# Attention kernel in two layers: the order of the work ahead of the first unit

## The chip, the cores and the metric

One Trainium2 chip, one of its cores. Times are microseconds of one execution on the device. Five engines work side by side, each through its own instructions in order: PE (TensorE, matmuls and turns), DVE (VectorE), ACT (ScalarE), POOL (GpSimd) and SP (SyncE, which here issues the DMAs from a queue). They meet through semaphores only. A shorter time is better.

## What is computed

x has 4 batches of 1024 tokens of 128 features. The first layer is an attention with 16 heads of 8 features in which only the 204 queries with the largest norm of each batch and head attend, over all 1024 keys; the other rows stay zero. The second layer is an attention with 8 heads of 16 features, in which four groups of tokens use 128, 64, 32 and 16 features. Cut to what matters:

```python
Q, K, V = proj(Wq, bq), proj(Wk, bk), proj(Wv, bv)            # (64, 1024, 8)
_, top_idx = jax.lax.top_k(jnp.linalg.norm(Q, axis=2), 204)
scores = einsum('bud,bld->bul', take(Q, top_idx), K) / 8 ** 0.5
out_full = zeros.at[:, top_idx].set(softmax(scores) @ V)
x = layernorm(x + out_full @ Wo.T + bo)
x = layernorm(x + second_attention(layernorm(x) * norm_w + norm_b) + x)
```

## The kernel before, in words

The program is written engine by engine; each engine's list of instructions is laid out by hand, and semaphores hold it where it needs another's result. It has three stages. Ahead of the units (the segment "first") come constants, the first weights, the projections of all four batches, and the selection of the 204 queries of all 64 heads on DVE. Then come the units of the first layer: 8 in a batch, 32 in all, two heads each. Then 64 units of the second layer, with the projections and norms between.

A unit of the first layer goes like this. POOL gathers its query rows from memory with four indirect DMAs (`gather_rows`). DVE splits them into parts of 16 bits and lays them out (`slot_rows`). PE turns them (`gather`), ACT copies them into `queries` (`copy_queries`). PE computes max scores, eight matmuls into three banks (`max_scores`), and DVE takes the maxima (`maximum`). From the maxima DVE makes the guard (`guard_parts`), PE turns it (`turn_guard`), DVE copies it out (`guard_copy`), and SP stores it into two rows of `queries` behind the 96 rows of parts. Only then do the real scores run (`scores`), ACT's exponentials, the sums over the values (`add_values`), and at the end POOL scatters the unit's rows with four indirect DMAs (`scatter_rows`). Units overlap: the rows of unit u + 2 are prepared during unit u, its max scores too. For the first two units (`AHEAD` = 2) this preparation stands in the segment "first": `first_units` on DVE and on PE.

What the change touches:
- Constants. POOL fills `o2w`, `rows` (the trace calls it att, whose space it shares) and `x1` (x in the trace) with zeros (lines 660 to 662), then makes the identity `ident` and the numbers `lane` (663 to 666), then fills the values `v1_all` and `v2_all` (v_all in the trace) and their columns of ones (667 to 671). DVE fills small constants and `ones_t` (949 to 953), waits for the identity, casts it to 16 bits (955), works out `first_row` from the lane numbers (956 to 962), and reports `c_rdy`, for which ACT, POOL and PE wait. Then it fills the 32 padding rows of `keys` and `queries` with zeros (965, 966).
- Biases. A bias is added by a matmul with three 16-bit parts of it, which `split_biases` makes in seven dependent instructions on DVE (972 to 983). The first two are split when the first weights are there (`w1_in`); PE starts on them (`b_rdy`, line 1231 is the matmul that adds a row of biases). The other six are split at the end of DVE's `first_units`.
- After the first split DVE fills two of the padding rows of `keys` with ones (988, the guard's factor) and the slots of the queries (989). ACT waits at its first values (`c_wide` of 4) for these two and POOL's two columns of ones.
- Start of the projections. PE computes q in eight halves (`first_q`, line 1235), ACT copies each out (856), DVE squares and adds (996, 997). The norms are turned by PE (1424); DVE takes the best eight of each head 26 times (1006 to 1009), and the row numbers (1033) release POOL's gathers.
- One bank, `xbank`, serves the turns of rows, of guards and of outputs in the order of `Segment.__init__`'s list; each use waits until the one before is read (`x_read`).

## Time and profile before

| what | value |
|---|---|
| median of 3 runs | 1077.78 us (1077.23, 1077.78, 1083.58) |
| the profiled execution | 1082.75 us, span 1080.8 us |
| PE busy, share of the span | 835.9 us, 77% |
| DVE busy | 753.1 us, 70% |
| ACT busy | 529.3 us, 49% |
| POOL busy | 397.3 us, 37% |
| mean granted clock of PE | 0.862 of 2.4 GHz |

The span is from the first instruction to the last of the profiled execution. A timeline row gives the start and the duration of an instruction (or of several alike, with their count), the engine, the line, the operation, what is written from what is read, and in brackets how long the engine had been idle before it and who ended that. The granted clock is 1.00 for 2.4 GHz and 0.50 for 1.2 GHz; its record begins at 29.1 us, and stretches ahead of that are shown as 1.00 whatever the clock was.

### The profile page before, as it was taken

Reading aid. Unit: us, or ns where it says so; the run is one execution under the profiler, and the core shown is the slowest. Engines: PE = TensorE matmul, PEld = TensorE weight load, DVE = VectorE, ACT = ScalarE, POOL = GpSimd, SP = SyncE. Lnnn points to the kernel's source line nnn. Section 1 sums busy time; section 2 is a strip of 40 time slices with the busy share of each in tenths; the row PEclk is TensorE's granted clock in tenths of the full one; section 3 lists DMA queues with packets and bytes.
Section 4 is the critical chain, followed back from the end, with each engine's and each line's share of the span. In section 5 each row is a group of like instructions: output and inputs, shape, how many; then the busy total and the mean of one; then the engine's idle time right before and its main releaser. Section 6 shows DMA issues by size and latency. Waiting matters only on the chain.

```text
span 1080.8 us, 25053 instructions
## 1 busy us (share of the span) xinstructions
PE 835.9 (77%) x8548; PEld 390.8 (36%) x8548; DVE 753.1 (70%) x1863; ACT 529.3 (49%) x1084; POOL 397.3 (37%) x354
## 2 busy tenths in 40 slices
PE   3600588877877888657989998889889888999994
PEld 2400133333333333332434444444434444444442
DVE  7895765666665566574876786768678766888771
ACT  1500144434443343533556665575555774666773
POOL 3322547777777775783312400124000060000000
PEclk9955588878887788786989998999899998999996
DMA  5540111222121112204301414112231114121100
GB/s 195 165 178 1 39 37 40 54 56 54 37 64 46 37 41 73 57 20 138 101 21 41 157 42 127 32 41 98 101 100 62 49 32 157 41 100 41 58 24 20
DMA packets 63448, 75.15 MB, mean 70 GB/s; under 512 B 14561, under 2 KB 37616, under 8 KB 63344
## 3 DMA queue, kind: packets, MB, share of 16 engines
q1 hardware_dynamic: 55152, 72.77, 20.5%
q0 software_dynamic: 8192, 1.03, 1.9%
q8 instruction: 61, 1.00, 0.4%
q14 instruction: 43, 0.35, 0.1%
HBM read 31.38 MB, written 29.25 MB: 56 GB/s over the span
## 4 chain that ended last, share of the span: by engine, by line
PE 39%; DVE 9%; POOL 5%; issue 5%; DMA 5%; ACT 4%; SPq 3%; DVEq 0%; ACTq 0%; POOLq 0%
PE vbank L1323 11%; PE sbank L1311 11%; PE mbank L1293 10%; DVE mx_halves L1055 4%; DMA queries<-g_row 3%; PE ybank L1235 2%; POOL attention L731 2%; DMA queries<-q_parts 2%; POOL q_sel L716 2%; PE xbank L1336 2%; DVE stats L1095 1%; PE ybank L1368 1%; ACT probs L782 1%; ACT fin_in L803 1%; SPq L509 1%
## 5 line engine op out<-in xcount | busy, mean ns | idle before, releaser
L1055 DVE TENSOR_REDUCE mx_halves<-mbank 128x1 f32<-128x512 f32 (+1 forms) x768 | 490.8, 684 | 183.9 <-PE mbank L1293 180.2
L782 ACT ACTIVATE probs<-sbank 128x512 f32<-128x512 f32 (+1 forms) x768 | 406.3, 566 | 254.7 <-PE sbank L1311 251.3
L1311 PE MATMUL sbank<-queries,keys 128*128 128x512 bf16 (+1 forms) x768 | 268.1, 399 | 48.2 <-ACT probs L782 27.8
L1323 PE MATMUL vbank<-probs,values 128*32 128x128 f32 (+1 forms) x6144 | 281.8, 290 | 6.0 <-ACT pv_sb L794 6.0
L1293 PE MATMUL mbank<-keys,queries 128*128 128x512 bf16 (+1 forms) x768 | 266.1, 429 | 17.2 <-DVE mx_halves L1055 14.6
L1323 PEld LDWEIGHTS vbank<-probs,values 128*32 128x32 f32 x6144 | 143.8, 114 | 199.9 <-issue 137.1
L731 POOL DMA_INDIRECT attention<-o_sel,indices x128 | 140.5, 1098 | 83.8 <-DVE o_sel L1091 46.7
L716 POOL DMA_INDIRECT q_sel<-q_tokens,indices x128 | 142.2, 1111 | 71.5 <-issue 71.5
L736 POOL TENSOR_TENSOR var<-mv,eps_t 128x8 f32<-128x8 f32 x12 | 2.4, 200 | 435.0 <-DVE mv L1099 435.0
L1293 PEld LDWEIGHTS mbank<-keys,queries 128*128 128x128 bf16 (+1 forms) x768 | 80.1, 115 | 114.1 <-DVE mx_halves L1055 38.8
L1311 PEld LDWEIGHTS sbank<-queries,keys 128*128 128x128 bf16 x768 | 68.7, 104 | 137.9 <-issue 68.9
L1256 PE MATMUL xbank<-ident_b,q_slots 102*96 102x102 bf16 x128 | 14.1, 243 | 84.3 <-DVE q_slots L1047 84.3
L789 ACT ACTIVATE queries<-xbank 96x408 bf16<-96x408 bf16 x32 | 16.2, 506 | 94.2 <-PE xbank L1256 91.4
L1078 DVE RECIPROCAL den<-xbank 128x4 f32<-128x4 f32 (+1 forms) x96 | 16.9, 176 | 56.8 <-PE xbank L1336 56.4
L1256 PEld LDWEIGHTS xbank<-ident_b,q_slots 102*96 102x96 bf16 x128 | 9.8, 144 | 91.6 <-DVE q_slots L1047 54.2
L1336 PE MATMUL xbank<-ident,pv_sb 128*128 128x128 f32 (+1 forms) x96 | 33.5, 349 | 7.2 <-ACT pv_sb L794 3.7
L794 ACT ACTIVATE pv_sb<-vbank 128x128 f32<-128x128 f32 (+1 forms) x96 | 25.8, 269 | 23.7 <-PE vbank L1323 23.7
L1433 PE MATMUL mbank<-ident,best 128*102 128x128 f32 x4 | 1.1, 422 | 45.3 <-DVE best L1018 45.3
L1070 DVE COPY g_row<-xbank 8x128 bf16<-8x128 bf16 (+1 forms) x96 | 19.3, 201 | 13.2 <-PE xbank L1301 12.4
L1064 DVE TENSOR_SCALAR g_part<-mx 128x4 bf16<-128x4 f32 (+1 forms) x96 | 24.1, 251 | 3.3
L1301 PE MATMUL xbank<-ident_b,g_part 128*8 128x128 bf16 (+1 forms) x96 | 23.2, 241 | 1.8 <-DVE g_part L1065 1.8
L1336 PEld LDWEIGHTS xbank<-ident,pv_sb 128*128 128x128 f32 (+1 forms) x96 | 13.5, 141 | 28.5 <-issue 14.6
(144 smaller groups left out, 664.7 us busy)
## 6 DMA issues: line engine op xcount, KB each, us to landing
keys<-k_parts SPq DMA_DIRECT2D x64, 192.0 KB
k_parts<-k_part SPq DMA_DIRECT2D x36, 256.0 KB, 3.1
values<-v_all SPq DMA_DIRECT2D x32, 256.0 KB
q_parts<-q_part SPq DMA_DIRECT2D x24, 256.0 KB
queries<-q_parts SPq DMA_DIRECT2D x32, 192.0 KB
values<-v_all SPq DMA_DIRECT2D x32, 128.0 KB
xT<-in_xT SPq DMA_DIRECT2D x7, 512.0 KB, 3.7
k_parts<-q_part SPq DMA_DIRECT2D x12, 256.0 KB, 3.2
```

The source lines that it names most:

```text
L716: pool.indirect_dma_start(q_sel[:, v % RING, i, :], None, token_rows(q1_dram), at).then_inc(rows_in[v % RING], 16)
L731: pool.indirect_dma_start(token_rows(att1_dram), at, o_sel[:, u % 2, i, :], None).then_inc(rows_out[u % 2], 16)
L782: act.activation(probs[:, kt % RING, 0:L.nq], sbank[kt % 2][:, 0:L.nq], ACT.Exp, scale=L.scale).then_inc(exp_done, 1)
L794: act.activation(pv_sb[:, u % 2, 0:L.qw], vbank[:, 0:L.qw], ACT.Copy).then_inc(pv_ev, 1)
L1055: dve.tensor_reduce(to, mbank[(2 * q + c) % M_BANKS][0:L.qw, :], AX_X, ALU.max).then_inc(max_red, 1)
L1064: own(seg, dve.tensor_scalar(g[:, 0, :], m, -1.0, None, ALU.mult))
L1256: ins = pe.transpose(xbank_b[0:ROWS, i * HALF:i * HALF + HALF], q_slots[:, v % 2, frm:frm + ROWS], ident_b[0:HALF, 0:HALF])
L1293: pe.matmul(mbank[(2 * q + c) % M_BANKS][0:L.qw, :], queries[:, s, c0:c0 + L.qw], keys[:, s, c * 512:c * 512 + 512], start=True, stop=True ...
L1301: pe.transpose(xbank_b[0:GUARD * QTS, 0:w], g_part[0:w, v % 2].rearrange("p a b -> p (a b)"), ident_b[0:w, 0:w]).then_inc(x_mm, 1)
L1311: pe.matmul(sbank[kt % 2][:, 0:L.nq], keys[:, s, kt * P:kt * P + P], queries[:, s, q0:q0 + L.nq], start=True, stop=True).then_inc(score_mm, 1)
L1323: ins = pe.matmul(vbank[VW * g:VW * g + VW, 0:w], values[:, s, c:c + VW], probs[:, kt % RING, g * w:g * w + w], start=(kt == 0), stop=(kt ...
L1336: pe.transpose(xbank[0:w, 0:P], pv_sb[:, u % 2, 0:w], ident[:, :]).then_inc(x_mm, 1)
```

## The change

It changes the order of work ahead of the units, and where some of it runs:
1. POOL makes the identity and the lane numbers first; the zero fills of `o2w`, `rows` and `x1` follow. Ahead of the value fills it waits for DVE's two padding fills (`c_pad` of 2).
2. DVE's fill of `ones_t` moves behind `first_row`. The padding fills move behind the first split of biases.
3. The fill of ones in two rows of `keys` moves from DVE to POOL, behind the columns of ones. PE waits for it (`c_ones`) ahead of the first gather, ACT's first values wait for `c_pool` of 7.
4. ACT runs an exponential on one column of `eps_t` as soon as the constants are there.
5. The split of the other six biases moves from the end of DVE's `first_units` to the place behind `merge`, ahead of the first rows of queries.
6. In `first_units` the first unit is prepared up to its guard ahead of the turn of the second unit's rows: on PE `gather` of unit 1 stands behind `turn_guard` of unit 0, on DVE `slot_rows` of unit 1 stands between `guard_parts` and `guard_copy` of unit 0, and the order of uses of `xbank` follows.

```diff
--- before.py
+++ after.py
@@ -122,7 +122,7 @@
         order = []
         if layer is None:
             order += [x for slot in sorted(self.steps) for x in self.steps[slot]]
-            order += [("gather", 0), ("gather", 1), ("guard", 0)] if after else []
+            order += [("gather", 0), ("guard", 0), ("gather", 1)] if after else []
         for u in range(n):
             at = [self.steps.get(u * self.slots + j, []) for j in range(self.slots)]
             guard = [("guard", u + 1)] if self.has(u + 1) else []
@@ -256,6 +256,7 @@
         lane = sb("lane", [P, 2], I32)
         lane_part = sb("lane_part", [P, 3], I32)
         first_row = sb("first_row", [P, 1])
+        first_use = sb("first_use", [P, 1])
         ones_t = sb("ones_t", [P, T])
 
 
@@ -339,6 +340,7 @@
         c_wide, c_pad = sem("wide_constants"), sem("padding_zeroed")
         xT_in, mid_in, fin_in_s = sem("xT_loaded"), sem("between_loaded"), sem("finish_loaded")
         xa_in = [sem(f"xT_batch_loaded{i}") for i in range(B)]
+        a_table, c_ones = sem("table_loaded"), sem("guard_keys_one")
         a_mm, a_read = sem("first_bank_written"), sem("first_bank_read")
         n2_rdy, best_rdy, rowno_rdy = sem("norms_ready"), sem("best_ready"), sem("row_numbers_ready")
         zero_out, q1_out = sem("zeros_stored"), sem("q1_stored")
@@ -657,18 +659,22 @@
         @block.gpsimd
         def _(pool):
 
-            pool.memset(o2w[:, :, :], 0.0).then_inc(w_zero, 1)
-            pool.memset(rows[:, 4:4 + SEG, :], 0.0).then_inc(w_zero, 1)
-            pool.memset(x1[:, :, :], 0.0).then_inc(w_zero, 1)
             pool.memset(ident[:, :], 0.0).then_inc(c_pool, 1)
             pool.iota(lane[:, :], pattern=[[0, 2]], base=0, channel_multiplier=1).then_inc(c_pool, 1)
             pool.wait_ge(c_pool, 2)
             pool.affine_select(ident[:, :], ident[:, :], [[-1, P]], ALU.not_equal, 1.0, 0, 1).then_inc(c_pool, 1)
+            pool.memset(o2w[:, :, :], 0.0).then_inc(w_zero, 1)
+            pool.memset(rows[:, 4:4 + SEG, :], 0.0).then_inc(w_zero, 1)
+            pool.memset(x1[:, :, :], 0.0).then_inc(w_zero, 1)
+            pool.wait_ge(c_pad, 2)
             pool.memset(v1_all[:, :, :, :, :], 0.0).then_inc(c_pool, 1)
             pool.memset(v2_all[:, :, :, :], 0.0).then_inc(c_pool, 1)
             pool.wait_ge(c_pool, 5)
-            pool.memset(v1_all[:, :, :, :, HD1:HD1 + 1], 1.0).then_inc(c_wide, 1)
-            pool.memset(v2_all[:, :, :, HD2:HD2 + 1], 1.0).then_inc(c_wide, 1)
+            pool.memset(v1_all[:, :, :, :, HD1:HD1 + 1], 1.0).then_inc(c_pool, 1)
+            pool.memset(v2_all[:, :, :, HD2:HD2 + 1], 1.0).then_inc(c_pool, 1)
+            pool.wait_ge(c_pool, 7)
+            pool.memset(keys[ROWS:KR, :, :], 1.0).then_inc(c_ones, 1)
+            pool.wait_ge(c_ones, 1)
             pool.wait_ge(c_rdy, 1)
 
             def split(no, src, part, rdy):
@@ -816,7 +822,7 @@
                 act.wait_ge(y_mm, seg.y(name, i) + 1)
                 if name == "v":
                     if seg.layer is None and i == 0:
-                        act.wait_ge(c_wide, 4)
+                        act.wait_ge(c_pool, 7)
                     if seg.layer is not None and i == 0:
 
                         act.wait_ge(kv_in[3], kv_count(seg.batch, L1, 7))
@@ -925,6 +931,7 @@
             act.sem_inc(exp_done, FREE_S)
             act.sem_inc(pv_ev, FREE_V)
             act.wait_ge(c_rdy, 1)
+            act.activation(first_use[:, :], eps_t[:, 0:1], ACT.Exp).then_inc(a_table, 1)
             act.wait_ge(w1_in, 16 * 6)
             run(act, body)
 
@@ -947,7 +954,6 @@
 
 
             dve.memset(ones_rows[:, :], 1.0).then_inc(c_vec, 1)
-            dve.memset(ones_t[:, :], 1.0).then_inc(c_vec, 1)
             dve.memset(eps_t[:, :], EPS).then_inc(c_vec, 1)
             dve.memset(power[:, :], -0.5).then_inc(c_vec, 1)
             dve.memset(minus[:, :], -1.0).then_inc(c_vec, 1)
@@ -958,12 +964,11 @@
                .then_inc(c_vec, 1)
             dve.tensor_scalar(lane_part[:, 2:3], lane[:, 0:1], B * H1, 7, ALU.bitwise_and, ALU.logical_shift_left)\
                .then_inc(c_vec, 1)
-            dve.wait_ge(c_vec, 9)
+            dve.wait_ge(c_vec, 8)
             dve.tensor_reduce(first_row[:, :], lane_part[:, :], AX_X, ALU.add).then_inc(c_vec, 1)
+            dve.memset(ones_t[:, :], 1.0).then_inc(c_vec, 1)
             dve.wait_ge(c_vec, 10)
             dve.nop().then_inc(c_rdy, 1)
-            dve.memset(keys[ROWS:KP, :, :], 0.0).then_inc(c_pad, 1)
-            dve.memset(queries[ROWS:KP, :, :], 0.0).then_inc(c_pad, 1)
 
             def split_biases(r0, r1, steps):
 
@@ -984,8 +989,8 @@
 
             dve.wait_ge(w1_in, 16 * 6)
             split_biases(0, 2, 0)
-            dve.wait_ge(c_pad, 2)
-            dve.memset(keys[ROWS:KR, :, :], 1.0).then_inc(c_wide, 1)
+            dve.memset(keys[ROWS:KP, :, :], 0.0).then_inc(c_pad, 1)
+            dve.memset(queries[ROWS:KP, :, :], 0.0).then_inc(c_pad, 1)
             dve.memset(q_slots[:, :, :].rearrange("p a b -> p (a b)").bitcast(F32), 0.0).then_inc(c_wide, 1)
 
             def squares(seg, n):
@@ -1152,16 +1157,17 @@
                 take_best(seg)
                 rank_rows(seg)
                 merge(seg)
-                for u in range(AHEAD):
-                    slot_rows(seg, u)
+                dve.wait_ge(w_in, W_DMAS)
+                split_biases(2, 4 + SEG, 6)
+                dve.wait_ge(c_wide, 1)
+                slot_rows(seg, 0)
                 for q in range(QTS):
                     maximum(seg, 0, q)
                 guard_parts(seg, 0)
+                slot_rows(seg, 1)
                 guard_copy(seg, 0)
                 for q in range(QTS - 1):
                     maximum(seg, 1, q)
-                dve.wait_ge(w_in, W_DMAS)
-                split_biases(2, 4 + SEG, 6)
 
             def first_layer(seg):
                 n = L1.units
@@ -1452,11 +1458,12 @@
             def first_units(seg):
 
                 pe.wait_ge(w_in, W_DMAS)
-                for u in range(AHEAD):
-                    gather(seg, u)
+                pe.wait_ge(c_ones, 1)
+                gather(seg, 0)
                 for q in range(QTS):
                     max_scores(seg, 0, q)
                 turn_guard(seg, 0)
+                gather(seg, 1)
                 for q in range(QTS - 1):
                     max_scores(seg, 1, q)
```

On POOL at the start of the program, before: fills (`att` is `rows`, `x` is `x1`, `v_all` the values) and the making of the identity.

```order
L660 MEMSET o2w 128x512
L661 MEMSET att 3x512
L662 MEMSET x 128x1024
L663 MEMSET ident 128x128
L664 ISA
L664 IOTA lane 128x2
L666 AFFINE_SELECT ident<-ident 128x128
L667 MEMSET v_all 128x4096
L668 MEMSET v_all 128x2048
```

On POOL at the same place with the change:

```order
L662 MEMSET ident 128x128
L663 ISA
L663 IOTA lane 128x2
L665 AFFINE_SELECT ident<-ident 128x128
L666 MEMSET o2w 128x512
L667 MEMSET att 3x512
L668 MEMSET x 128x1024
L670 MEMSET v_all 128x4096
L671 MEMSET v_all 128x2048
L673 MEMSET v_all 128x128
L674 MEMSET v_all 128x64
L676 MEMSET keys 2x4096
```

The identity stands ahead of the three zero fills now, the fills of the values are behind them as before, and the fill of two rows of keys has come to POOL.

On DVE at the same time, from `first_row` on, before; the operations from `cum<-att` to the last `biases` are the first split of biases.

```order
L962 TENSOR_REDUCE first_row<-lane_part 128x1
L965 MEMSET keys 32x2048
L966 MEMSET queries 32x2048
L972 CAST cum<-att 3x256
L974 TENSOR_TENSOR att<-att,cum 3x256
L976 CAST cum<-att 3x256
L978 TENSOR_TENSOR att<-att,cum 3x256
L979 TENSOR_SCALAR biases<-cum,ident 3x256
L981 SCALAR_TENSOR_TENSOR biases<-cum,ident,biases 3x256
L983 SCALAR_TENSOR_TENSOR biases<-att,ident,biases 3x256
L988 MEMSET keys 2x4096
L989 MEMSET q_slots 102x480
```

On DVE at the same place with the change:

```order
L968 TENSOR_REDUCE first_row<-lane_part 128x1
L969 MEMSET ones_t 128x1024
L977 CAST cum<-att 3x256
L979 TENSOR_TENSOR att<-att,cum 3x256
L981 CAST cum<-att 3x256
L983 TENSOR_TENSOR att<-att,cum 3x256
L984 TENSOR_SCALAR biases<-cum,ident 3x256
L986 SCALAR_TENSOR_TENSOR biases<-cum,ident,biases 3x256
L988 SCALAR_TENSOR_TENSOR biases<-att,ident,biases 3x256
L992 MEMSET keys 32x2048
L993 MEMSET queries 32x2048
L994 MEMSET q_slots 102x480
```

The split no longer has the two padding fills ahead of it; they stand behind it, and the fill of ones (`ones_t`) ahead of it.

On DVE at the end of `first_units` before, with the second split behind unit 1's maxima: `indices` (below) are the row numbers for POOL's gathers, the operations on `q_slots` and `q_rest` are `slot_rows` of unit 0 and, where they come again, of unit 1, `mx_halves` are maxima, `g_part` and `g_row` the guard.

```order
L1063 TENSOR_REDUCE mx<-mx_halves 102x4
L1064 TENSOR_SCALAR g_part<-mx 102x4
L1065 SCALAR_TENSOR_TENSOR g_part<-mx,g_part 102x4
L1070 COPY g_row<-xbank 8x102
L1055 TENSOR_REDUCE mx_halves<-mbank 102x1 x6
L972 CAST cum<-att 3x768
L974 TENSOR_TENSOR att<-att,cum 3x768
L976 CAST cum<-att 3x768
L978 TENSOR_TENSOR att<-att,cum 3x768
L979 TENSOR_SCALAR biases<-cum,ident 3x768
L981 SCALAR_TENSOR_TENSOR biases<-cum,ident,biases 3x768
L983 SCALAR_TENSOR_TENSOR biases<-att,ident,biases 3x768
```

On DVE with the change, from the row numbers on:

```order
L1038 TENSOR_TENSOR indices<-ranked_row,row_f 102x128
L977 CAST cum<-att 3x768
L979 TENSOR_TENSOR att<-att,cum 3x768
L981 CAST cum<-att 3x768
L983 TENSOR_TENSOR att<-att,cum 3x768
L984 TENSOR_SCALAR biases<-cum,ident 3x768
L986 SCALAR_TENSOR_TENSOR biases<-cum,ident,biases 3x768
L988 SCALAR_TENSOR_TENSOR biases<-att,ident,biases 3x768
L1049 CAST q_slots<-q_sel 102x4x8x3
L1050 TENSOR_TENSOR q_rest<-q_sel,q_slots 102x32
L1051 CAST q_slots<-q_rest 102x4x8x2
L1052 TENSOR_TENSOR q_slots<-q_rest,q_slots 102x4x8
```

The six biases are split at once after the row numbers, and nothing stands between the maxima of unit 1 and the first layer's units any more.

On PE at the same place, before: turns of the selection (`best`), turns of rows (`q_slots`), max scores (`mbank<-keys,queries`), and the turn of the guard (`g_part`).

```order
L1433 MATMUL mbank<-ident,best 102x128 x4
L1433 MATMUL sbank<-ident,best_row 102x128 x4
L1256 MATMUL xbank<-ident_b,q_slots 96x102 x8
L1293 MATMUL mbank<-keys,queries 102x512 x8
L1301 MATMUL xbank<-ident_b,g_part 8x102
L1293 MATMUL mbank<-keys,queries 102x512 x6
```

On PE at the same place with the change:

```order
L1439 MATMUL mbank<-ident,best 102x128 x4
L1439 MATMUL sbank<-ident,best_row 102x128 x4
L1262 MATMUL xbank<-ident_b,q_slots 96x102 x4
L1299 MATMUL mbank<-keys,queries 102x512 x8
L1307 MATMUL xbank<-ident_b,g_part 8x102
L1262 MATMUL xbank<-ident_b,q_slots 96x102 x4
L1299 MATMUL mbank<-keys,queries 102x512 x6
```

Four of the eight turns, those of unit 1, moved behind the max scores and the guard of unit 0.

## Rows read from the trace of the kernel before

**Rows 1.** Timeline, DVE at the start: start us, duration us, engine, line, operation

```profile
3.42 5.25 DVE L955 CAST ident_b<-ident 128x128 bf16<-128x128 f32 x1 [1.32 <-POOL ident L666]
...
9.54 1.76 DVE L965 MEMSET keys<- 32x2048 uint32 x1 [0.60 <-DVE first_row L962]
...
13.47 0.28 DVE L972 CAST cum<-att 3x256 bf16<-3x256 f32 x1
...
17.09 3.47 DVE L988 MEMSET keys<- 2x4096 bf16 x1 [0.91 <-issue]
```

**Rows 2.** Timeline, POOL at the start

```profile
0.73 0.53 POOL L660 MEMSET o2w<- 128x512 f32 x1 [0.29 <-POOLq L1543]
...
2.54 0.20 POOL L663 MEMSET ident<- 128x128 f32 x1
...
3.34 3.51 POOL L667 MEMSET v_all<- 128x4096 f32 x1
6.79 1.80 POOL L668 MEMSET v_all<- 128x2048 f32 x1
```

**Rows 3.** Timeline, PE in the projections of q

```profile
16.44 0.58 PE L1231 MATMUL mbank<-biases,ones_rows 3*128 3x512 bf16 x1 [16.44 <-DVE biases L983]
...
16.95 2.07 PE L1235 MATMUL mbank<-wqT,xT 128*128 128x128 f32 x8
...
29.43 1.16 PE L1235 MATMUL mbank<-wqT,xT 128*128 128x128 f32 x8
...
35.62 0.63 PE L1424 MATMUL mbank<-ident,n 128*128 128x128 f32 x4 [0.51 <-DVE n L997]
```

**Rows 4.** DMA from 0 to 20 us: GB/s in 40 slices of 0.5 us

```profile
GB/s 0 0 0 66 66 262 401 347 283 114 107 172 369 418 352 401 393 393 410 322 225 40 122 2 34 8 2 1 385 393 410 401 418 410 393 401 410 418 156 0
```

**Rows 5.** Timeline, DVE and ACT from the selection to unit 2's rows

```profile
97.03 0.29 DVE L1033 TENSOR_TENSOR indices<-ranked_row,row_f 102x128 int32<-102x128 f32 x1
...
105.19 0.22 DVE L1044 CAST q_slots<-q_sel 102x96 bf16<-102x96 f32 x1 [7.87 <-DMA q_sel<-q_tokens,indices]
...
106.99 0.51 ACT L789 ACTIVATE queries<-xbank 96x408 bf16<-96x408 bf16 x1 [10.72 <-PE xbank L1256]
...
110.79 0.22 DVE L1044 CAST q_slots<-q_sel 102x96 bf16<-102x96 f32 x1 [4.59 <-DMA q_sel<-q_tokens,indices]
...
118.86 0.20 DVE L1070 COPY g_row<-xbank 8x102 bf16<-8x102 bf16 x1 [0.43 <-PE xbank L1301]
...
123.06 0.86 DVE L972 CAST cum<-att 3x768 bf16<-3x768 f32 x1
...
128.81 1.27 DVE L1055 TENSOR_REDUCE mx_halves<-mbank 102x1 f32<-102x512 f32 x2
...
130.72 0.22 DVE L1044 CAST q_slots<-q_sel 102x96 bf16<-102x96 f32 x1
```

**Rows 6.** Timeline, PE in the same stretch

```profile
112.29 4.47 PE L1293 MATMUL mbank<-keys,queries 128*102 128x512 bf16 x8
...
118.76 3.31 PE L1293 MATMUL mbank<-keys,queries 128*102 128x512 bf16 x6
...
121.86 0.55 PE L1311 MATMUL sbank<-queries,keys 128*128 128x408 bf16 x1
...
131.78 0.57 PE L1256 MATMUL xbank<-ident_b,q_slots 102*96 102x102 bf16 x4 [7.34 <-DVE q_slots L1047]
```

**Rows 7.** Timeline, POOL: last gather of five units, first scatter

```profile
125.28 1.18 POOL L716 DMA_INDIRECT q_sel<-q_tokens,indices  x1 [0.30 <-issue]
145.28 1.10 POOL L731 DMA_INDIRECT attention<-o_sel,indices  x1 [18.82 <-DVE o_sel L1091]
```

**Rows 8.** Windows: stretch, busy us (count) by engine, granted clock, DMA share, GB/s

```profile
128.10:138.30 10.20, 6.52 (x46) 2.35 (x46) 6.16 (x15) 2.44 (x5) 0.00 (x0) 0.50 0.01 3
138.30:144.80 6.50, 4.70 (x57) 2.23 (x56) 4.00 (x13) 3.02 (x7) 0.00 (x0) 1.00 0.21 71
126.50:237.00 110.50, 85.33 (x808) 35.94 (x808) 69.11 (x175) 42.97 (x96) 70.28 (x64) 0.80 0.18 46
```

## The prediction

> **What bounds the kernel now.** I read the page first (busy shares and the 40 slices), then the timeline of the first 22 us and of the stretch from 97 to 146 us engine by engine, then the waits and the windows between. The page names TensorE (PE) as the busiest engine, but the change touches only the stretch ahead of the units, about the first 145 us, and there other things set the time.
>
> Up to 16.44 us PE does nothing: it waits for the split of the first two biases [rows 3]. That split runs on VectorE (DVE) at 13.47, behind two fills of keys and queries at 9.54 and after it (1.76 us each, only the first is shown), and these behind the cast of the identity, which begins at 3.42 and takes 5.25 us [rows 1]. GpSimd's (POOL's) two value fills begin at 3.34 and end at 6.79 + 1.80 = 8.59, and the cast ends at 8.67 [rows 1, 2]: it stood until the fills were over. From the first matmul on everything hangs on PE: eight halves of the q projection, squares behind each, norms turned at 35.62 [rows 3], then the selection on DVE until the row numbers are out at 97.03 + 0.29 = 97.32 [rows 5].
>
> Ahead of the units the second stretch begins. DVE idles 7.87 us for the rows of unit 0 and 4.59 more for those of unit 1 [rows 5]; PE scores unit 0 only from 112.29, after both [rows 6]. After unit 1's first maxima DVE splits the other six biases, 123.06 to 128.81 [rows 5], and only then prepares the rows of unit 2 (130.72). PE has idled 7.34 us for them when it turns them at 131.78 [rows 6].
>
> Past this the units follow each other. POOL's gathers and scatters come close to binding, but POOL waited 18.82 us for the first outputs before the scatter at 145.28 [rows 7]. So what the pipeline gains ahead of it passes through POOL too.
>
> **The change, part by part, on the clock of the profiled execution.**
>
> *Start.* POOL's identity group took from 2.54 until the cast was released at 3.42 [rows 1, 2]. Now it comes first, at 0.73: done at 1.61. The three fills that stood there (0.73 to 2.54, 1.81 us [rows 2]) follow and end near 3.4. The cast's cost is bounded by the rows from both sides: released at once, or held until these fills end, 3.5. I take the late end, since in before it was held to the last fill. Then the lane arithmetic and the fill of ones; before, from the cast's end (8.67) to the next fill (9.54) passed 0.87 us [rows 1], and the ones fill adds about 0.9 (worked out from 1.76 for 2048 columns). DVE is ready at 5.3.
>
> The split also needs the first weights. The bytes up to the last of these small loads are 524 KB of x, 197 KB of weights and a few KB. Adding up the half-microsecond slices, 712 KB have moved by 4.5 us; then the rate falls for three slices, as in a transfer of tiny pieces, and from 6.0 us it is back at 369 GB/s with the next x [rows 4]. I take 6.0 for the weights' arrival. Bounds: 5.3 (ready DVE) and 7.5, by when the transfers behind them have moved 0.6 MB more. From the split's start to PE's first matmul: 16.44 - 13.47 = 2.97 [rows 1, 3]. PE starts at 6.0 + 0.1 + 2.97 = 9.1 instead of 16.4: **7.4 us**. By 10 us 2.4 MB have moved [rows 4], more than all four x and the first weights come to (2.3); PE wants the second x only 5 us after its start, the others later.
>
> The displaced work has cover. On DVE the fills of keys and queries (3.5) and of the query slots now run from 9.1 to about 13.9. The first q half (0.5 + 2.07 [rows 3]) and its copy, as long as the 0.51 of [rows 5] or a little more, are ready at about 12.2, so DVE is some 1.7 late at the first square. Before, with the keys fill until 20.56 [rows 1] ahead of them, the squares were also late and were done 0.1 before 35.62 with PE's halves; the lag is no larger now. POOL's value fills (5.25) wait for DVE's and run from about 13 to 18.5, the keys fill of 3.47 [rows 1] behind them to about 22.5; their readers come after 30. ScalarE's table load moves into a stretch in which it waits anyway, and its first copy is on time without it; worth nothing, since PE has further banks.
>
> How fast PE gets through the q halves depends on its clock. Eight matmuls take 2.07 us at 16.95 and 1.16 at 29.43 [rows 3]: the first five halves ran at the low level (1.2 GHz), the last three at the high one. I assume the rise comes as long after the first matmul as before. If it never came, three halves would cost 1.1 more each: 3.4 lost. Two halves sooner: 2.3 gained.
>
> *First units.* Take the rows of unit 0 at 105.19 as fixed, less the shift above. The second split (5.75) now starts at 97.4 and ends at 103.2, 2 us ahead of the rows: nothing. They are turned and ScalarE's copy of them ends at 106.99 + 0.51 = 107.5 [rows 5], so the max scores of unit 0 start near 107.6 instead of 112.29: they no longer wait for unit 1's rows. From that start to the guard's copy passed 118.86 - 112.29 = 6.6 [rows 5, 6]; now the rows of unit 1 (there by 110.79) are prepared in between, 131.78 - 130.72 = 1.0 as for unit 2, some 0.6 of it beyond PE's turn of the guard. So the copy is at 114.8, 4.1 sooner. Then unit 1's rows must be turned and copied, 1.3 as in unit 0 (105.19 + 1.0 to 107.5), ahead of its scores: these start at 116.35 instead of 118.76, 2.4 sooner [rows 6]. The guard rows reached the first scores within 121.86 - 119.06 = 2.8 [rows 5, 6], so by 117.8, before PE gets there (119.4).
>
> DVE's first six maxima of unit 1 ended with the split's start at 123.06; now at 120.7. No split follows, the last two maxima are at once there, and unit 2's rows begin 130.72 - 128.81 = 1.9 later [rows 5]: 122.6 rather than 130.72. The turn on PE is at 123.7 instead of 131.78: **8.1 us**. Of this 5.75 is the split, 2.4 the reordering.
>
> *After.* Everything later hangs on this chain. POOL ends the gathers of the first five units at 126.5 and still waits about 10 of its 18.82 us [rows 7]. In the 110.5 us that hold this wait and the first batch it ran 64 gathers and scatters [rows 8], at 1.40 each some 90 of the 91.7 left: no more than 2 us to spare, but it is not yet what the units wait for. I count the shift as kept.
>
> *A rule that speaks against the second part.* The split's first cast at 123.06 took 0.86 beside gathers, and the gather at 125.28 took 1.18 [rows 5, 7]: POOL was not held up. The Trainium skill (SBUF — State Buffer, SBUF: two separate sides) says that DVE's two-port casts keep POOL from writing the descriptors of its DMAs. By that rule the split, now beside the very gathers that unit 0 waits for, would delay them.
>
> *Sum.* 7.4 + 8.1 = 15.5 us. The profiled execution took 1082.75, so 1067.2 for its like; the median of the three runs is 1077.78, 5 us lower, so **1062.3** for the median, which I forecast as 1062.
>
> **The rivals.**
>
> *First term lost.* POOL's fills now run beside the squares. If they held DVE's two-input squares as they held the cast, the first square would come at 22.5, not at 14, about 2 us later than the end of the keys fill of before (17.09 + 3.47 [rows 1]) behind which the squares stood, and the norms would be no sooner than the 35.62 of before. For it: the cast's 5.25. Against it: no row shows such an operation beside a fill. Only the unit term is left: 1069.7. The Trainium skill (SBUF — State Buffer, Who interferes with whom) has it that a DVE operation with two SBUF inputs meets only POOL instructions that read SBUF, which a fill does not; by this the term stands, and no run here shows it yet.
>
> *Second term mostly lost.* The split holds up the first four gathers by as much as its own length: rows at 111 instead of 105.2, the unit term falls to 8.1 - 5.75 = 2.4 and the time to 1068. Against it stand the gathers at their usual time [rows 7].
>
> *Nothing gained.* PE starts early but some later load or POOL takes the shift back: 1077.8. POOL's 10 us of idle time left speak against it.
>
> *Slower.* The clock in the units. Between 128.1 and 138.3 it was at the low level and 46 matmuls took 6.52 us of PE, 142 ns each; between 138.3 and 144.8 at the high one 57 took 4.70, 82 ns [rows 8]. Its mean over the first batch is 0.80. That stretch's 808 matmuls would take 48 us more of PE wholly at the low level than wholly at the high, so each 0.1 of granted clock is worth 9.7 us a batch, 39 over four. If the new phase of the units against the clock's steps lowered the mean to 0.76, the gain would be gone; at 0.73 the kernel would be at 1089, over 1% slower. For it: the clock swings all the time. Against: nothing that makes it swing changes in the units. The other sign of this is nearer: PE's gap before 131.78 falls from 7.3 to below 2 us, and if the clock no longer falls at 128.1, up to 1.7 us are gained.
>
> **How the numbers follow.** About 1% (10.8 us) is what a measurement of this kernel can tell from no change. Both terms hold: 0.70, 1062, own range 1057 to 1066. First term lost: 0.11, 1070 (in part: 1066). Second mostly lost: 0.09, 1068. Nothing gained: 0.05. Slower: 0.05. Faster by over 1% means below 1067: the first case nearly whole and a small part of the next two, 0.70. Within 1%: 0.25. Slower: 0.05. The range that leaves 2 in 10 out goes from 1056.5 (two q halves sooner at the high clock, 2.3, and 1.7 in unit 0) to 1070.5, which takes in the two one-term cases.
>
> **What would show it.** Right: PE's first matmul at 9 us; the squares undelayed by fills that run from 13 to 22; norms turned near 28; row numbers near 90; unit 0's max scores 10 us after its first gather; no PE gap over 2 us before unit 2's rows; POOL's wait at its first scatter near 10 us. Wrong: a cast that ends after 6 us, a first matmul that waits for weights beyond 7.5, squares longer than 0.7, a later gather, or a granted clock in the units below 0.76.

## The result and the profile after

The changed kernel took 1061.47 us (median of 4 runs, 1058.45 to 1063.66), the kernel before 1080.01 in its then 4 runs: a ratio of 0.984, 95% interval 0.9803 to 0.9877, so 1.2 to 2.0% less. Forecast were 1062 (1056.5 to 1070.5) and faster by over 1%. The profiled executions took 1062.73 and 1082.75, 20.0 us apart, where my sum had 15.5. The engines' shares are within a point of those before and the mean granted clock of the profiled execution is the same (0.862): the change took time off the beginning, not work off an engine.

The start after, from the timeline (start us, duration us, engine, line, operation; to be read against [rows 1 to 3]):

```profile
1.53 0.52 POOL L666 MEMSET o2w<- 128x512 f32 x1
1.61 0.52 DVE L961 CAST ident_b<-ident 128x128 bf16<-128x128 f32 x1 [0.58 <-POOL ident L665]
...
5.59 0.28 DVE L977 CAST cum<-att 3x256 bf16<-3x256 f32 x1 [2.13 <-DMA att<-in_bv]
...
8.56 0.58 PE L1237 MATMUL mbank<-biases,ones_rows 3*128 3x512 bf16 x1 [8.56 <-DVE biases L988]
...
9.07 2.08 PE L1241 MATMUL mbank<-wqT,xT 128*128 128x128 f32 x8
...
12.75 3.52 POOL L670 MEMSET v_all<- 128x4096 f32 x1 [9.27 <-DVE queries L993]
...
13.23 0.63 DVE L1001 TENSOR_TENSOR cum<-q_tokens_all 128x512 f32<-128x512 f32 x1
...
13.79 1.16 PE L1241 MATMUL mbank<-wqT,xT 128*128 128x128 f32 x8
...
15.81 0.68 DVE L1001 TENSOR_TENSOR cum<-q_tokens_all 128x512 f32<-128x512 f32 x1
...
24.20 0.63 PE L1430 MATMUL mbank<-ident,n 128*128 128x128 f32 x4 [0.51 <-DVE n L1002]
```

The split's first cast waits for the last of the first weights (`<-DMA att<-in_bv`), no longer for fills. PE starts at 8.56 instead of 16.44. The third q half already runs at the high clock (1.16 us for eight matmuls at 13.79). POOL's fill of the values runs beside the squares, and these take their 0.68. The norms are turned at 24.20 instead of 35.62.

The first units after, same view, against [rows 5 to 7]:

```profile
85.61 0.29 DVE L1038 TENSOR_TENSOR indices<-ranked_row,row_f 102x128 int32<-102x128 f32 x1
85.81 0.54 DVE L977 CAST cum<-att 3x768 bf16<-3x768 f32 x1
...
86.92 1.63 POOL L722 DMA_INDIRECT q_sel<-q_tokens,indices  x1 [32.70 <-issue]
...
94.18 0.22 DVE L1049 CAST q_slots<-q_sel 102x96 bf16<-102x96 f32 x1 [2.86 <-DMA q_sel<-q_tokens,indices]
...
96.63 4.48 PE L1299 MATMUL mbank<-keys,queries 128*102 128x512 bf16 x8 [0.75 <-ACT queries L795]
...
103.60 0.19 DVE L1075 COPY g_row<-xbank 8x102 bf16<-8x102 bf16 x1
...
111.30 0.22 DVE L1049 CAST q_slots<-q_sel 102x96 bf16<-102x96 f32 x1
...
112.37 0.58 PE L1262 MATMUL xbank<-ident_b,q_slots 102*96 102x102 bf16 x4 [2.40 <-DVE q_slots L1052]
...
124.47 0.19 DVE L1096 TENSOR_TENSOR o_sel<-xbank,den 102x32 f32<-102x32 f32 x1
...
124.97 1.10 POOL L737 DMA_INDIRECT attention<-o_sel,indices  x1 [9.67 <-DVE o_sel L1096]
```

From the row numbers to the turn of unit 2's rows it is 112.37 - 85.61 = 26.76 us, before 131.78 - 97.03 = 34.75 [rows 5, 6]: 7.99 less. PE's wait there fell from 7.34 to 2.40, POOL's before its first scatter from 18.82 to 9.67. The first gather, and the instruction that writes unit 0's outputs, were these before:

```profile
98.33 1.34 POOL L716 DMA_INDIRECT q_sel<-q_tokens,indices  x1 [32.80 <-issue]
...
144.79 0.19 DVE L1091 TENSOR_TENSOR o_sel<-xbank,den 102x32 f32<-102x32 f32 x1
```

The rest of the program by stage, in windows (stretch, length, busy us of PE, PEld, DVE, ACT, POOL with counts, granted clock, DMA share, GB/s), first of before, then of the changed kernel; each pair is the rest of the first layer's units and then the second layer:

```profile
145.00:521.00 376.00, 293.75 (x2757) 125.56 (x2757) 233.98 (x582) 152.83 (x342) 269.51 (x244) 0.81 0.21 55
521.00:1080.80 559.80, 488.56 (x5538) 236.78 (x5535) 409.56 (x1051) 346.35 (x694) 80.28 (x68) 0.94 0.21 68
```

```profile
125.00:498.00 373.00, 290.80 (x2754) 126.04 (x2757) 233.43 (x582) 152.97 (x342) 269.73 (x244) 0.81 0.22 56
498.00:1060.80 562.80, 476.52 (x5447) 237.27 (x5535) 409.91 (x1051) 346.30 (x694) 80.30 (x68) 0.93 0.22 68
```

PE's smaller busy time in the last row comes with fewer records (5447 matmuls instead of 5538, of the same program), so it is not read as less work. The 20.0 us are thus 11.4 up to the row numbers, 8.0 from there to unit 2's rows, 0.9 within unit 0, some 3 more in the first layer, and 3 given back in the second. The last two can't be told from chance: over the 14 profiled executions the second layer, which is the same in all, took 555.5 to 565.1 us, and the first layer's units behind unit 0 took 368 to 376.

### The profile page after: what moved, and what is told of

It is laid out like the page before. It is cut to its first block, busy times and chain, and to the rows that moved or that the text cites. A ratio compares the mean times of both kernels' runs of the same rounds, so it can differ in the third digit from the quotient of the medians.

```text
span 1060.8 us, 24962 instructions
## 1 busy us (share of the span) xinstructions
PE 818.0 (77%) x8455; PEld 390.1 (37%) x8548; DVE 744.2 (70%) x1862; ACT 529.6 (50%) x1085; POOL 401.5 (38%) x355
## 4 chain that ended last, share of the span: by engine, by line
PE 38%; DVE 9%; issue 6%; POOL 6%; ACT 5%; DMA 4%; SPq 4%; ACTq 0%; DVEq 0%; POOLq 0%
PE vbank L1329 11%; PE sbank L1317 10%; PE mbank L1299 9%; DVE mx_halves L1060 4%; DMA queries<-g_row 2%; PE ybank L1241 2%; ACT probs L788 2%; POOL attention L737 2%; DMA queries<-q_parts 2%; PE xbank L1342 2%; POOL q_sel L722 2%; PE ybank L1374 1%; DVE stats L1100 1%; ACT fin_in L809 1%; SPq L511 1%
## 5 line engine op out<-in xcount | busy, mean ns | idle before, releaser
L1317 PE MATMUL sbank<-queries,keys 128*128 128x512 bf16 (+1 forms) x677 | 244.8, 398 | 62.8 <-ACT probs L788 32.1
L1299 PE MATMUL mbank<-keys,queries 128*128 128x512 bf16 (+1 forms) x766 | 263.2, 425 | 20.0 <-DVE mx_halves L1060 15.0
L800 ACT ACTIVATE pv_sb<-vbank 128x128 f32<-128x128 f32 (+1 forms) x96 | 25.8, 269 | 24.2 <-PE vbank L1329 24.1
```

What stands on the lines that cost most here:

```text
L800: act.activation(pv_sb[:, u % 2, 0:L.qw], vbank[:, 0:L.qw], ACT.Copy).then_inc(pv_ev, 1)
L1299: pe.matmul(mbank[(2 * q + c) % M_BANKS][0:L.qw, :], queries[:, s, c0:c0 + L.qw], keys[:, s, c * 512:c * 512 + 512], start=True, stop=True ...
L1317: pe.matmul(sbank[kt % 2][:, 0:L.nq], keys[:, s, kt * P:kt * P + P], queries[:, s, q0:q0 + L.nq], start=True, stop=True).then_inc(score_mm, 1)
```

## The experiments

The clock's rise is read from the record of granted clock and the first matmul from the timeline; "row numbers" is the instruction that writes `indices`.

**One part at a time.** Four kernels on one chip, with 4, 4, 5 and 10 runs, against 14 of before. The changed kernel with the first units in the old order (start only):

```diff
-order += [("gather", 0), ("guard", 0), ("gather", 1)] if after else []
+order += [("gather", 0), ("gather", 1), ("guard", 0)] if after else []
# first_units on DVE and PE as before: rows of both units, maxima, guard, maxima, split
```

> The changed kernel with the first units prepared in the order of before (both units' rows turned before the first max scores, the six biases split after unit 1's maxima); the start is that of the change. Theory (the two parts add up): PE's first matmul at 8.6 us as with the change, row numbers near 85.6 to 89 depending on when the clock rises in the q halves, and from the row numbers to the turn of unit 2's rows the 34.75 us of before; time 11.4 below before at most, 7.9 at least: 1066 to 1072 against a before of 1078 to 1080. Rival (the start's gain is eaten up by POOL or a load behind it): row numbers early, but the turn of unit 2's rows later than 34.75 us behind them, time within 3 us of before.

Before with the two edits of the first units (first the split, in `first_units` on DVE, then the guard; PE's part and the order of `xbank` as in the change, not printed):

```diff
-for u in range(AHEAD):
-    slot_rows(seg, u)
+dve.wait_ge(w_in, W_DMAS)
+split_biases(2, 4 + SEG, 6)
+slot_rows(seg, 0)
...
 guard_parts(seg, 0)
+slot_rows(seg, 1)
 guard_copy(seg, 0)
...
-dve.wait_ge(w_in, W_DMAS)
-split_biases(2, 4 + SEG, 6)
```

> The kernel before with only the two edits in the first units: the six biases split while the rows arrive, and unit 0's guard ahead of the turn of unit 1's rows. Theory: PE's first matmul at 16.4 and row numbers at 97 as before (93.6 if the clock rises early), the turn of unit 2's rows 26.8 us behind the row numbers instead of 34.75; time 8 below before, 1070 to 1072. Rival (the split holds up the gathers): rows of unit 0 more than 2 us later than the 8.2 us behind the row numbers of before, and a gain of 6 or less.

Before with the split's move alone, and with the guard's alone (the respective lines of that diff):

> The kernel before with only the split of the six biases moved to the wait for rows. Theory: its 5.75 us come off whole: turn of unit 2's rows 29.0 us behind the row numbers, time 5.75 below before. Rival (the split's place hid part of a wait for rows of unit 2 or for the guard, so that less comes off): 31 to 34 us behind the row numbers.

> The kernel before with only unit 0's guard ahead of the turn of unit 1's rows; the split stays behind unit 1's maxima. Theory: 2.4 us come off: turn of unit 2's rows 32.3 us behind the row numbers, time 2.4 below before, which the timing can hardly tell from nothing. Rival (unit 1's copy now stands on the path and takes it back): 34 to 35 us behind the row numbers. In all three runs whose first matmul stands at 16.4 us the clock's rise tells more: if it belongs to the late start, it comes near 29 us again and the row numbers at 97; if it is a matter of phase, it differs between them.

The row numbers and the turn of unit 2's rows, from the timelines, in this order:

```profile
85.19 0.29 DVE L1038 TENSOR_TENSOR indices<-ranked_row,row_f 102x128 int32<-102x128 f32 x1
119.38 0.58 PE L1262 MATMUL xbank<-ident_b,q_slots 102*96 102x102 bf16 x4 [7.23 <-DVE q_slots L1052]
```

```profile
97.01 0.29 DVE L1033 TENSOR_TENSOR indices<-ranked_row,row_f 102x128 int32<-102x128 f32 x1
123.72 0.38 PE L1256 MATMUL xbank<-ident_b,q_slots 102*96 102x102 bf16 x4 [1.95 <-DVE q_slots L1047]
```

```profile
96.69 0.29 DVE L1033 TENSOR_TENSOR indices<-ranked_row,row_f 102x128 int32<-102x128 f32 x1
126.22 0.38 PE L1256 MATMUL xbank<-ident_b,q_slots 102*96 102x102 bf16 x4 [1.91 <-DVE q_slots L1047]
```

```profile
94.72 0.29 DVE L1033 TENSOR_TENSOR indices<-ranked_row,row_f 102x128 int32<-102x128 f32 x1
126.67 0.57 PE L1256 MATMUL xbank<-ident_b,q_slots 102*96 102x102 bf16 x4 [7.16 <-DVE q_slots L1047]
```

| kernel | row numbers to unit 2's turn | off the 34.75 | ratio to before (95%) |
|---|---|---|---|
| start only | 34.19 | 0.6 | 0.9904 (0.9877 to 0.9932) |
| both edits of the units | 26.71 | 8.0 | 0.9915 (0.9883 to 0.9947) |
| split alone | 29.53 | 5.2 | 0.9942 (0.9913 to 0.9972) |
| guard alone | 31.95 | 2.8 | 0.9994 (0.9961 to 1.0028) |

The parts add up: 1 - 0.9904 and 1 - 0.9915 make 1.8%, the whole has 1.6 (1.2 to 2.0). The split takes 5.2 and the guard 2.8 of the 8.0. The guard's 2.8 us are plain in its trace and not to be told from nothing in its time. Against each of the rivals stands a row: nothing took the start's gain back, and rows of unit 0 came at most 0.3 later than before. The distance does not vary by chance: it is 26.71 to 26.76 us in all nine profiles of kernels with both edits, those below among them, and 34.75 and 34.77 in the two of before.

**Is the start's further gain the change's own?** The changed kernel and the one before once more, unaltered, and the changed kernel without ACT's early exponential:

```diff
-act.activation(first_use[:, :], eps_t[:, 0:1], ACT.Exp).then_inc(a_table, 1)
```

> The changed kernel once more, on the chip and beside the runs of before that the next three share. Theory (the clock's rise in the q halves differs from run to run, and comes soon behind an early first matmul): first matmul at 8.6 us, rise 4 to 9 us behind it, row numbers between 85 and 88, and 26.8 us from there to the turn of unit 2's rows; ratio to before 0.980 to 0.988. Rival (the 11.4 us of the first profile are the change's own, whatever the clock does): row numbers at 85.6 again within 0.2.

> The changed kernel without ACT's exponential on one column, so that the load of the activation table falls ahead of its first copy of q again. Theory (ACT's first copy is not on the path, PE has further banks): row numbers where the changed kernel of this set has them for the same rise of the clock, time within 1 us of it. Rival (part of the start's gain beyond the 7.9 us of PE's first matmul is the table load's 1.28 us): row numbers and time 1.3 us later.

> The kernel before once more, for a further look at when the clock rises. Behind a first matmul at 16.4 us the rise came 12.7, 12.6, 12.0 and 7.5 us later so far, behind one at 8.3 to 8.6 after 4.4, 4.7, 4.9, 6.9 and 10.0. Theory (a later first matmul waits longer for the rise, by a cause these runs don't show): again 12 to 13 us, row numbers near 97. Rival (the wait differs from run to run, whatever the kernel, and the first profiles had one from either end): anything between 4 and 13 us, row numbers from 93.5 to 97.

| kernel | first matmul | clock's rise | norms turned | row numbers |
|---|---|---|---|---|
| before | 16.44 | 29.1 | 35.62 | 97.03 |
| before, again | 16.43 | 23.9 | 33.33 | 94.73 |
| changed | 8.56 | 13.3 | 24.20 | 85.61 |
| changed, again | 8.65 | 15.5 | 25.21 | 86.62 |
| table load back | 8.48 | 18.5 | 26.50 | 87.91 |

Timeline of PE in the second profile of before (the halves change pace at 24.0):

```profile
22.02 2.06 PE L1235 MATMUL mbank<-wqT,xT 128*128 128x128 f32 x8
24.01 0.38 PE L1231 MATMUL sbank<-biases,ones_rows 3*128 3x512 bf16 x1
24.32 1.16 PE L1235 MATMUL sbank<-wqT,xT 128*128 128x128 f32 x8
...
33.33 0.63 PE L1424 MATMUL mbank<-ident,n 128*128 128x128 f32 x4 [0.51 <-DVE n L997]
```

The same kernel had its rise 12.7 us behind the first matmul in one execution and 7.5 in another; the changed one 4.7 and 6.9. A q half takes 2.54 us at the low level and 1.41 at the high, so each us of delay costs 1 - 1.41 / 2.54 = 0.44. With that the five rows fit one line: from the first matmul to the turned norms 13.6 us + 0.44 times the delay, within 0.1. So the 11.4 us between the first two profiles are 7.9 of PE's start and (12.7 - 4.7) x 0.44 = 3.5 of the clock. The table load is worth nothing that shows: that kernel lies on the line too. Its row numbers did come 1.29 us behind those of the repeated changed kernel, the very amount of the rival, but its rise was 3.1 us further from its first matmul, and 0.44 of that is 1.4, less 0.2 for a first matmul that came sooner. Its time was 1062.90 and that of the repeated changed kernel 1058.58, further apart than the 1 us that I expected; the ratios to before, 0.9848 (0.9795 to 0.9902) and 0.9819 (0.9775 to 0.9863), don't tell the two from each other.

Whether an earlier first matmul shortens the delay is not settled. In five profiles with the late start (these two and the three kernels with the edits of the units) it was 12.7, 7.5, 12.6, 12.0 and 7.5, in five with the change's start 4.7, 6.9, 10.0, 4.4 (start only) and 4.9 (the kernel below in which POOL multiplies). The two groups overlap, and what decides it within a group these runs don't show. So it stays open whether the 3.5 us are the change's own or a draw of these two executions.

The second execution of before also takes back the 0.9 us within unit 0. From the turn of unit 2's rows to unit 0's outputs it was 144.79 - 131.78 = 13.0 us in the first, 124.47 - 112.37 = 12.1 in the changed kernel, and 12.1 in the second too, though PE had idled there nearly as long as in the first (timeline of PE, then DVE):

```profile
129.50 0.58 PE L1256 MATMUL xbank<-ident_b,q_slots 102*96 102x102 bf16 x4 [7.04 <-DVE q_slots L1047]
...
141.62 0.19 DVE L1091 TENSOR_TENSOR o_sel<-xbank,den 102x32 f32<-102x32 f32 x1
```

What goes with it is how long the clock stays at its low level behind that turn: until 138.3 in the first, 6.5 us, but 3.6 in the second and 3.2 in the changed kernel.

**Can the clock be had earlier?** The changed kernel with matmuls on the cast identity ahead of PE's wait for weights, whose results nobody reads (`wide` is the same identity read four times, 512 columns); in the second kernel also while the first rows are gathered:

```diff
 pe.wait_ge(c_rdy, 1)
+for _ in range(10):
+    pe.matmul(ybank[:, :], ident_b[:, :], wide, start=True, stop=True)
 pe.wait_ge(w1_in, 16 * 6)
...
 pe.wait_ge(c_ones, 1)
+pe.wait_ge(y_read, 2)          # second kernel only, 18 matmuls
+for _ in range(18):
+    pe.matmul(ybank[:, :], ident_b[:, :], wide, start=True, stop=True)
 gather(seg, 0)
```

> The changed kernel with ten matmuls of 512 columns on the cast identity, whose results nobody reads, on PE ahead of its wait for the first weights (from about 3.6 to 8 us). Theory (the rise follows PE's work, whatever it is): the clock is at its high level at the first q half or one half later, a half takes 1.4 us from the start, row numbers 2 us earlier than in the changed kernel of this set, near 83.5; time 1 to 3 us less. Rival (the rise is tied to a time in the run, or the first halves are slow for another reason, such as x still arriving): the first two halves take 2.5 us as before, row numbers unchanged, time unchanged or up to 1 us more where the added matmuls outlast the weights.

> As the last, and 18 more such matmuls on PE while the first rows are gathered, behind the selection's turns. Theory: the clock is high when unit 0's rows come, and PE's work from the turn of unit 2's rows to unit 0's output, 12.1 us in the first profile of the changed kernel with a third of it at the low level, takes 11 or less; row numbers to unit 0's output 37.5 to 38 us instead of 38.9; time 1 us less than the last. Rival (the maxima on DVE pace PE so that the clock falls again before the units): 38.9 again, time as the last.

The first of them, timeline of PE and DVE:

```profile
3.58 4.13 PE L1533 MATMUL ybank<-ident_b 128*128 128x512 bf16 x10 [3.58 <-DVEq L971]
...
8.60 1.16 PE L1241 MATMUL mbank<-wqT,xT 128*128 128x128 f32 x8
...
13.12 0.63 DVE L1001 TENSOR_TENSOR cum<-q_tokens_all 128x512 f32<-128x512 f32 x1
...
23.85 0.64 PE L1430 MATMUL mbank<-ident,n 128*128 128x128 f32 x4 [2.54 <-DVE n L1002]
```

Every q half ran at 1.16. Yet the norms came only 1.4 us sooner than in the changed kernel of the same set, 23.85 against 25.21: now PE waits 2.54 us for DVE, whose squares begin at 13.12, behind the padding fills. The time was 1058.39 against the changed kernel's 1058.58: no difference. Row numbers came at 84.7, not near the 83.5 expected. In the second kernel the further matmuls ended too soon, and PE idled 6.52 us until the rows came; the clock was low again from 91.8 (timeline of PE, then a window):

```profile
83.48 4.80 PE L1535 MATMUL ybank<-ident_b 128*128 128x512 bf16 x18
94.80 0.57 PE L1262 MATMUL xbank<-ident_b,q_slots 102*96 102x102 bf16 x4 [6.52 <-DVE q_slots L1052]
...
91.80:108.90 17.10, 10.22 (x27) 3.64 (x28) 10.91 (x27) 1.52 (x3) 13.44 (x13) 0.50 0.21 47
```

From the row numbers to unit 0's output it was 38.6 us, near the 38.9 of the rival, and its time was 1062.31. What a high clock at the first unit's rows would be worth it does not tell.

So I moved the padding fills to POOL, behind the value fills, with the early matmuls in place:

```diff
-dve.memset(keys[ROWS:KP, :, :], 0.0).then_inc(c_pad, 1)
-dve.memset(queries[ROWS:KP, :, :], 0.0).then_inc(c_pad, 1)
...
-pool.wait_ge(c_pad, 2)
+pool.wait_ge(b_rdy, 1)
 pool.memset(v1_all[:, :, :, :, :], 0.0).then_inc(c_pool, 1)
...
 pool.wait_ge(c_pool, 7)
+pool.memset(keys[ROWS:KP, :, :].bitcast(F32), 0.0).then_inc(c_pad, 1)
+pool.wait_ge(c_pad, 1)
+pool.memset(queries[ROWS:KP, :, :].bitcast(F32), 0.0).then_inc(c_pad, 1)
+pool.wait_ge(c_pad, 2)
```

> The kernel with ten early matmuls on PE, and the two padding fills of keys and queries moved from VectorE to GpSimd, behind the value fills, which begin when the first split is done. Theory (with PE at its high clock VectorE's fills ahead of the squares had become the limit, norms turned at 23.85): squares begin near 10.7 and keep PE's pace of 1.4 us a half, norms turned at 21.9 to 22.1, row numbers at 82.8 to 83.0, time 1.8 below the kernel with the early matmuls alone, 3.5 below the changed kernel. Rival (fills hold two-input squares after all, now that they run beside each of them): squares over 0.8 us, norms later than 23.85.

```profile
3.58 4.45 PE L1535 MATMUL ybank<-ident_b 128*128 128x512 bf16 x10 [3.58 <-DVEq L975]
...
11.48 0.69 DVE L1003 TENSOR_TENSOR cum<-q_tokens_all 128x512 f32<-128x512 f32 x1 [2.91 <-ACT q_tokens_all L866]
...
13.75 2.04 PE L1243 MATMUL mbank<-wqT,xT 128*128 128x128 f32 x8
```

The same ten matmuls, and this time the rise came at 15.6, 12.0 us behind the first of them: three q halves at the low level, norms at 25.05, and 1059.77 us, no better than the change. DVE did what was expected: it waits for PE again (2.91 us) and its squares take 0.69 beside POOL's fills. But work on PE beforehand does not reliably bring the clock, and none of the three kernels beats the changed one by anything that can be measured.

**What holds a DVE instruction beside POOL.** Two kernels, one execution each (1061.14 and 1059.14 us, which can't price effects of this size), so the traces decide. In the first POOL does not wait ahead of the value fills (only the fill of ones in `keys` waits for `c_pad`), in the second it multiplies ahead of them:

```diff
-pool.wait_ge(c_pad, 2)         # first kernel
 pool.memset(v1_all[:, :, :, :, :], 0.0).then_inc(c_pool, 1)
...
+for i in range(3):             # second kernel, behind the wait
+    pool.tensor_tensor(rest[:, :], ones_t[:, :], ones_t[:, :], ALU.mult).then_inc(x_step, 1)
+    pool.wait_ge(x_step, i + 1)
```

> The changed kernel without GpSimd's wait ahead of the value fills, so that these run from 3.5 to 8.9 us, where the first split's casts begin at 5.6. Theory (a cast on VectorE stands while GpSimd's fills follow each other without a gap, as the cast of the identity did for 5.25 us): the split's first cast lasts until about 8.9, PE's first matmul at about 11.9, 3.3 later than 8.6, row numbers later by up to that. Rival (the changed kernel's cast of the identity took only 0.52 us beside a fill, so casts slip in between): first cast at most 0.6 us, first matmul by 9.2.

> The changed kernel with three multiplications of 1024 columns (2.1 us each, result unused) on GpSimd ahead of its value fills, from 12.8 to 19.1 us, beside the squares; they read from SBUF, as the fills don't. By the traces so far squares beside fills take 0.68 us, so what holds VectorE is not GpSimd being busy. Theory (a square has two inputs from SBUF and shares a read port with GpSimd): squares in that stretch take up to 2 us or alternate with the multiplications, norms later by 2 to 5 us. Rival (only casts meet GpSimd's work): squares 0.68 throughout, norms as in the changed kernel. The Trainium skill (SBUF — State Buffer, Who interferes with whom) has the theory as a rule for a VectorE operation with two SBUF inputs against a GpSimd one that reads SBUF.

Timelines, first POOL and DVE with the fills at once, then DVE and POOL with the multiplications:

```profile
6.89 1.79 POOL L670 MEMSET v_all<- 128x2048 f32 x1
...
5.35 3.47 DVE L977 CAST cum<-att 3x256 bf16<-3x256 f32 x1 [1.89 <-DMA att<-in_bv]
```

```profile
1.61 1.87 DVE L966 CAST ident_b<-ident 128x128 bf16<-128x128 f32 x1 [0.58 <-POOL ident L666]
...
12.76 7.42 POOL L673 TENSOR_TENSOR rest<-ones_t 128x1024 f32<-128x1024 f32 x3 [9.36 <-DVE queries L998]
...
13.21 0.63 DVE L1006 TENSOR_TENSOR cum<-q_tokens_all 128x512 f32<-128x512 f32 x1
...
14.47 1.65 DVE L1006 TENSOR_TENSOR cum<-q_tokens_all 128x512 f32<-128x512 f32 x1
...
21.36 0.68 DVE L1006 TENSOR_TENSOR cum<-q_tokens_all 128x512 f32<-128x512 f32 x1
```

With the fills at once the split's first cast stood 3.47 us, until the second value fill was over at 8.68, and PE's first matmul came at 11.51 instead of 8.56. So POOL's new wait is worth 3 us of the start. Beside multiplications three squares took 1.65 to 1.66 us each and the next 0.68 again; norms were turned at 26.87, 2.6 us later than the line above has for this run's rise. So the squares are held by POOL work that reads, not by fills. The first square is an exception: it began 0.45 us behind the first multiplication and took 0.63, and that multiplication took 2.83 us where the other two took 2.22. There POOL paid; why, this run does not show. The Trainium skill (SBUF — State Buffer, Who interferes with whom) states that a VectorE instruction with two SBUF inputs contends with GpSimd work that reads SBUF and not with work that only writes it. With that one exception the runs agree: 0.68 beside fills, 1.65 beside multiplications.

## Why the prediction was right, and which term was not

The time and the direction were right, and both terms of the sum came out near their size. That the median came within 1 us of the forecast was in part luck. The profiled execution was forecast at 1067.2 and took 1062.73: the gain was 4.5 us larger than my sum, 3.5 of it by the clock. For the median I took off the 5 us by which the profiled execution of before lay above its median; that of the changed kernel lay only 1.3 above. The two misses nearly cancel. And the before has a spread of its own: 1077.78 in three runs, 1080.01 with a fourth, 1074.7 to 1078.2 on other chips. Point by point:

- *What bounds the start.* Right. Taking away what stood ahead of the split moved PE's first matmul, and with it norms, selection and row numbers; the start alone gives 0.9904.
- *DVE ready at 5.3, weights at 6.0.* DVE was ready much earlier, at 3.46, and the weights a little: the cast began at 5.59, PE at 8.56 where I had 9.1. The term measured 7.9 instead of 7.4. I let the cast of the identity stand until the third zero fill was over; it slipped in after the first, 0.52 us. In the kernel with multiplications and in that with the table load back, whose fills and cast are the same, it stood 1.87 as I had assumed. Both bounds were real; neither was on the path, since the weights come later.
- *The clock in the q halves.* This step failed: "I assume the rise comes as long after the first matmul as before." It came 4.7 us behind it, not 12.7, and that is 3.5 us, beyond the 2.3 I allowed: norms were turned at 24.2 where I had 28, row numbers out near 86 where I had 90. The delay differs between executions of one kernel (7.5 and 12.7 for before), so the profile I had read held one draw near the long end. The term to write was a range, 0.44 us for each us of delay.
- *Cover of the displaced work.* Right. Squares began at 13.23 (I had 13.9) and took 0.63 to 0.69 beside the fills. The rival in which the fills hold them fell, in the change and with POOL's fills moved beside all of them.
- *The gathers.* "POOL was not held up" was nearly right. The first gather beside the split took 1.63 us instead of 1.34, and the rows came 94.18 - 85.61 = 8.57 behind the row numbers instead of 8.16. That is 0.4 us, not the 5.75 of the rival. It belongs to the split: the first gather took 1.62 to 1.64 us in all ten profiles with the split beside it and 1.34 in the four without. The rule that I held against the second part has this sign; here it cost one gather 0.3 us, about half of one of the split's casts (0.54), and the gathers behind it nothing.
- *First units.* 8.1 forecast, 7.99 measured. The parts, 5.75 and 2.4, were measured alone as 5.2 and 2.8. Of the split's 0.5 less, the rows of unit 0 explain 0.3: they came 8.44 behind the row numbers in that kernel, 8.16 in before. The rest is open.
- *The clock in unit 0.* Not shown as a gain of the change. PE's gap closed to 2.4 us, a little over the 2 that I had named, and unit 0 ended 0.9 us sooner still: its outputs are written 38.9 us behind the row numbers instead of 47.8. But the clock fell all the same, at 112.2, and the second execution of before had the same 0.9 with its gap of 7.04. The "up to 1.7 us" of the prediction stands there without its working.
- *Everything later hangs on this chain.* Right for the first layer: POOL's wait fell to 9.67 (about 10 forecast) and did not vanish, and the shift of 20 us at the first scatter is there at the end too. The second layer's 3 us are within what it differs by between executions anyway.
- *Slower, by the clock in the units.* It did not come: 0.81 in the units before and after.
- *The range.* Its lower end does not follow from what is named for it: 1062.3 less 2.3 and 1.7 is 1058.3, not 1056.5.

## What to carry to other kernels

Work that fills memory belongs where its engine waits anyway, and ahead of the first matmul only what that matmul needs: here the 7.9 us by which it came sooner were still there at the row numbers and at the first scatter, and the whole time agrees as far as its spread allows. A stall on the longest chain is best priced from the distance between two instructions on it, row numbers to unit 2's rows here; that distance showed 2.8 us that ten timed runs could not. What a clock does in one profile is one draw: take it from several profiles, or carry it as a range.

## What the runs showed of the hardware that I had not expected

The clock's rise came 4.4 to 12.7 us behind PE's first matmul in q halves that follow each other with the same small gaps, and differed by 5.2 between two executions of one kernel. Ten matmuls ahead of them brought it 3.7 and 2.9 us behind the first of these in two kernels and 12.0 in a third.

A cast on DVE can stand not for one fill of POOL but for a whole row of them that follow without a gap (5.25 and 3.47 us). Not always: at one and the same place in the code, beside three such fills, it slipped in behind the first in seven profiles (0.52) and stood to the end of the third in two (1.87).
